# A decoder layer with two attentions and experts: cross scores, counts and value projections in another order

**Profile.** How to read it: one execution, slowest core, us unless ns; L and a number is a source line. 1 busy time by engine, 2 the same in 40 slices (tenths; PEclk the granted TensorE clock), 3 DMA queues, 4 the chain that set the end, 5 groups by cost and what they waited for, 6 DMA issues and landing times.

```text
span 2146.5 us, 36160 instructions
## 1 busy us (share of the span) xinstructions
PE 1618.2 (75%) x9826; PEld 1082.1 (50%) x9826; DVE 1478.6 (69%) x3704; ACT 1510.5 (70%) x3759; POOL 325.1 (15%) x1060
## 2 busy tenths in 40 slices
PE   3655655767787788788788887887769888888992
PEld 2433433444555455555555555555445556546892
DVE  3878988888887877768788877787773323352525
ACT  5878887878888888778788888776844333353671
POOL 1112121111111111111111111111200000031106
PEclk8777877879989999989899999898878898899996
DMA  3000000000000000100100001000000024211334
GB/s 101 14 11 8 25 10 9 16 19 19 18 27 17 18 14 16 31 16 16 33 16 19 16 16 33 14 16 18 9 9 13 18 71 153 84 57 32 95 92 130
DMA packets 58276, 72.44 MB, mean 34 GB/s; under 512 B 6288, under 2 KB 51088, under 8 KB 57744
## 3 DMA queue, kind: packets, MB, share of 16 engines
q1 hardware_dynamic: 54928, 61.11, 9.2%
q0 software_dynamic: 3072, 8.39, 1.3%
HBM read 50.47 MB, written 19.01 MB: 32 GB/s over the span
## 4 chain that ended last, share of the span: by engine, by line
PE 38%; issue 27%; DVE 23%; ACT 6%; POOL 3%; DVEq 2%; DMA 1%; POOLq 0%; SPq 0%; ACTq 0%
PE sc L585 6%; PE os_ps L599 6%; PE pt L591 5%; PE bank_b L765 4%; DVE next L1093 4%; PE ox_ps L599 3%; DVE below L1082 3%; DVE neg_max L1140 3%; DVE ps_sb L1131 2%; PE sc L839 2%; PE bank_a L576 2%; PE bank_a L575 2%; POOL y_pick L548 1%; DVE below L1090 1%; PE bank_a L609 1%
## 5 line engine op out<-in xcount | busy, mean ns | idle before, releaser
L871 ACT ACTIVATE side_unused<-s_sb,neg_cut 128x512 bf16<-128x512 f32 x512 | 366.2, 736 | 0.2 <-POOL neg_cut L470 0.2
L894 ACT ACTIVATE px_sb<-sc,neg_max 128x512 f32<-128x512 f32 x256 | 174.4, 692 | 193.2 <-DVE neg_max L1140 193.2
L1140 DVE TENSOR_REDUCE neg_max<-sc 128x1 f32<-128x512 f32 x256 | 164.4, 683 | 208.2 <-PE sc L585 208.0
L1131 DVE SCALAR_TENSOR_TENSOR ps_sb<-s_sb,found,ps_sb 128x512 f32<-128x512 f32 x256 | 181.4, 745 | 120.9 <-issue 87.7
L863 ACT ACTIVATE s_sb<-sc 128x512 f32<-128x512 f32 x256 | 150.9, 601 | 138.6 <-PE sc L585 138.5
L591 PE MATMUL pt<-ident,ps_sb 128*128 128x128 f32 x1024 | 152.5, 293 | 97.8 <-ACT px_T L906 51.0
L599 PE MATMUL os_ps<-ps_T,vs_sb 128*64 128x256 f32 x1024 | 183.4, 520 | 35.4 <-DVE rows_ok L1112 35.4
L875 ACT ACTIVATE side<-s_sb,neg_cut 128x512 bf16<-128x512 f32 x256 | 183.8, 727 | 22.1 <-POOL neg_cut L454 22.0
L591 PEld LDWEIGHTS pt<-ident,ps_sb 128*128 128x128 f32 x1024 | 117.4, 148 | 157.3 <-issue 92.3
L906 ACT COPY px_T<-pt 128x512 f32<-128x512 f32 x256 | 139.6, 600 | 78.2 <-PE pt L591 76.7
L591 PE MATMUL pt<-ident,px_sb 128*128 128x128 f32 x1024 | 168.0, 313 | 25.9 <-ACT px_sb L894 24.6
(11 more groups left out here) (228 smaller groups left out, 3476.1 us busy)
## 6 DMA issues: line engine op xcount, KB each, us to landing
ws_pair<-w_self SPq DMA_DIRECT2D x96, 128.0 KB, 2.1
wx_pair<-w_cross SPq DMA_DIRECT2D x96, 128.0 KB, 2.0
x_pages<-blank SPq DMA_DIRECT2D x3, 1664.0 KB, 12.4
x_page<-x_pages SPq DMA_DIRECT2D x39, 128.0 KB, 2.1
y_rows<-y_page SPq DMA_DIRECT2D x39, 128.0 KB, 1.7
w_gu<-w_gate_up SPq DMA_DIRECT2D x8, 512.0 KB, 4.7
x_T<-xT SPq DMA_DIRECT2D x4, 512.0 KB, 4.0
x_res<-x SPq DMA_DIRECT2D x4, 512.0 KB, 3.9
```

Source lines behind the costliest of these rows:

```text
L871: ins = nc.scalar.activation(side_unused[:, i, :], s_sb[:, j, i, :], ACT.Sign, bias=neg_cut[:, j, c, i:i + 1], scale=1.0, accum_out=sides[ ...
L894: nc.scalar.activation(px_sb[:, k, :], sc[h][:], ACT.Exp, bias=neg_max[:, k:k + 1], scale=1.0, accum_out=sumx[:, pair % 2, at:at + 1]).the ...
L1131: nc.vector.scalar_tensor_tensor(out=ps_sb[:, i, :], in0=s_sb[:, g % RING, i, :], scalar=found[:, g % RING, 1, i:i + 1], in1=ps_sb[:, i, : ...
L1140: nc.vector.tensor_reduce(neg_max[:, k:k + 1], sc[h][:], AX.X, ALU.max, negate=True).then_inc(max_ready, 1)
```

**Timings so far.**

- median of 3 runs: 2151.51 us (2146.79 to 2153.34)
- the profiled execution's own time: 2148.26 us
- its span: 2146.5 us
- TensorE (PE) busy: 1618.2 us, 75%
- ScalarE (ACT) busy: 1510.5 us, 70%
- VectorE (DVE) busy: 1478.6 us, 69%
- GpSimd (POOL) busy: 325.1 us, 15%
- 800 to 1000 us: PE, ACT, DVE busy: 163.31, 158.13, 153.01 us of 200
- 1600 to 1700 us: PE, ACT, DVE busy: 84.94, 41.08, 37.44 us of 100
- chain that ended last: PE 38%, issue 27%, DVE 23%, ACT 6%

**Computes.**

```python
# self attention: only the 51 highest scores of a row are kept
dots = einsum('bhid,bhjd->bhij', q, k) * 256 ** -0.5
thresh = top_k(dots, 51)[0][..., -1:]
attn = softmax(where(dots >= thresh, dots, mask_value))
x = layernorm(x + merge(attn @ relu(v)) @ W_out.T + b_out)
# cross attention: keys and values from a context of width 192
sim = einsum('bhid,bhjd->bhij', x @ w_q, context @ w_k) * 64 ** -0.5
x = layernorm(x + merge(softmax(sim) @ (context @ w_v)) @ w_o + b_o)
# experts: 2 of 8 for each token
probs = softmax(x @ gate_w.T); two highest, normalised
x = layernorm(x + sum_e routed_e * ((silu(gate_e) * up_e) @ down_e))
```

**Modification.** TensorE: in each step the first cross scores go ahead of the weighing of self values and of the spreading of the inverse sums, and those two swap places. The value projection does the first halves of all four token tiles, then the second halves. ScalarE: the third counts of score tiles 2 and 3 of group p-2 come in step p, behind the copies of the next group's first scores; they stood at the end of step p-1. The copy of the high part of the cross keys goes ahead of the second cross exponentials. VectorE: the search below the cut in tiles 2 and 3 goes ahead of the low part of the queries. The router's first part moves by a step, and its loads go ahead of the blanking of pages.

```diff
 project_v(w, in0, in1, rows):
-                for c in range(NT):
-                    tok = slice(c * P, (c + 1) * P)
-                    nc.tensor.matmul(bank_a[:, tok], in0[:, tok], w[:, 2, 0, :], start=True, stop=False)
-                    last = nc.tensor.matmul(bank_a[:, tok], in1[:, tok], w[0:rows, 2, 1, :], start=False, stop=True)
+                for part, source in enumerate((in0, in1)):
+                    for c in range(NT):
+                        tok = slice(c * P, (c + 1) * P)
+                        last = nc.tensor.matmul(bank_a[:, tok], source[:, tok], w[0:(P, rows)[part], 2, part, :], start=(part == 0 and c == 0), stop=(part == 1 and c == NT - 1))
 TensorE, step p:
                 self_scores(p, 0)
-                if 0 <= p - SORT + 1 < B - 1:
-                    find_logits(p - SORT + 1)
                 turn_cross(p, 2 * c - 1)
+                cross_scores(p, 0)
+                (spread_self, spread_cross: unchanged, moved here)
                 if weigh is not None:
...
                     weigh_values(os_ps, vs_sb[:, weigh // 2 % 3], ps_T, weigh % 2).then_inc(pvs_done, 1)
-                (spread_self, spread_cross)
-                cross_scores(p, 0)
                 turn_self(p, 0)
...
                 turn_cross(p, 2 * c)
+                b = p - SORT + 1
+                if 0 <= b < B - 1:
...
+                    turn_rows(b, pt)
...
-                b = p - SORT + 2
+                b = p - SORT + 1
                 if 0 <= b < B - 1:
...
-                    turn_rows(b, pt)
+                    find_logits(b)
 ScalarE, step p:
                 if before is not None:
                     copy_turned_cross(2 * before + 1)
+                if soon is not None:
+                    count(soon, 2, 2)
+                    count(soon, 2, 3)
...
                     count(cut, 2, 0)
                     count(cut, 2, 1)
+                if k is not None:
+                    (kx_high: unchanged, moved here)
                 if crossing is not None:
                     exp_cross(2 * crossing + 1, 0)
                     exp_cross(2 * crossing + 1, 1)
                 if old is not None:
                     copy_turned_self(old, 2)
                     copy_turned_self(old, 3)
-                if cut is not None:
-                    count(cut, 2, 2)
-                    count(cut, 2, 3)
                 if k is not None:
-                    (kx_high)
                     act.wait_ge(qx_proj, k + 1)
                     nc.scalar.copy(qx_high[:], bank_a[:]).then_inc(qx_high_ready, 1)
                 if soon is not None:
                     exp_self(soon, 0)
                     exp_self(soon, 1)
 VectorE, step p:
+                if low is not None:
+                    next_below(low, 2)
                 if m is not None:
                     rest_of_q(bank_a, qs_low, qs_high, qks_ready, qs_high_ready, m + 1)
                 if low is not None:
-                    next_below(low, 2)
                     pick(low)
```

More of the change, by code:

```diff
@@ L399, in _ @@
                     sp.wait_ge(page_consts, 6)
+                    for b in range(B - 2):
+                        load_sorted(b)
                     for third in range(3):
@@ L403, in _ @@
                     sp.dma_start(y_rows[EARLY_PAGES * PAGE:, :].rearrange("(n p) d -> p n d", p=P), blank[:, 0:PAGES - EARLY_PAGES, :]).then_inc(blank_sent, 16)
-                    for b in range(B - 2):
-                        load_sorted(b)
                 if p == SORT:
@@ L528, in _ @@
                     nc.gpsimd.tensor_copy(steps_f[:], steps_i[:]).then_inc(page_consts, 1)
-                if p == SORT + 6:
+                if p == SORT + 7:
                     pool.wait_ge(blank_sent, 64)
@@ L699, in _ @@
                 self_scores(p, 0)
-                if 0 <= p - SORT + 1 < B - 1:
-                    find_logits(p - SORT + 1)
                 turn_cross(p, 2 * c - 1)
-                if p == SORT + 3:
+                if p == SORT + 4:
                     count_places(0, 0, EARLY)
[L705 to L712, removed]
+                cross_scores(p, 0)
                 n = spread_self(p)
@@ L727, in _ @@
                     spread_inverse(bank_a, invx[:, n % 2]).then_inc(invx_spread, 1)
-                cross_scores(p, 0)
+                if weigh is not None:
+                    for h in range(2):
+                        pe.wait_ge(turned_s[h], 2 * (weigh + 1))
+                    pe.wait_ge(vs_copied, weigh // 2 + 1)
+                    after(pe, ok_read, 2 * upto(p - 2, NG))
+                    if weigh % 2 == 0:
+                        after(pe, os_ready, weigh // 2)
+                    weigh_values(os_ps, vs_sb[:, weigh // 2 % 3], ps_T, weigh % 2).then_inc(pvs_done, 1)
                 turn_self(p, 0)
@@ L768, in _ @@
                 turn_cross(p, 2 * c)
+                b = p - SORT + 1
+                if 0 <= b < B - 1:
+                    pe.wait_ge(moe_loaded[b], 16)
+                    for h in range(2):
+                        pe.wait_ge(turned_s[h], 2 * NG)
+                        after(pe, turned_x[h], upto(2 * c + 1, 2 * NG))
+                    turn_rows(b, pt)
                 b = turning(p)
@@ L954, in _ @@
                     exp_cross(2 * crossing, 1)
-                if p == SORT + 1:
+                if p == SORT + 2:
                     route_exp(0, 0, EARLY)
@@ L979, in _ @@
                     copy_turned_cross(2 * crossing)
+                b = p - SORT + 1
+                if 0 <= b < B - 1:
+                    copy_x2(b, pt)
                 b = turning(p)
@@ L993, in _ @@
                     count(cut, 2, 1)
+                if k is not None:
+                    act.wait_ge(kx_proj, k + 1)
+                    after(act, sx_ready, TP * k)
+                    nc.scalar.mul(kx_high[:], bank_b[:], SCALE["cross"]).then_inc(kx_high_ready, 1)
                 if crossing is not None:
@@ L999, in _ @@
                     copy_turned_self(old, 3)
-                if cut is not None:
-                    count(cut, 2, 2)
-                    count(cut, 2, 3)
                 if k is not None:
-                    act.wait_ge(kx_proj, k + 1)
-                    after(act, sx_ready, TP * k)
-                    nc.scalar.mul(kx_high[:], bank_b[:], SCALE["cross"]).then_inc(kx_high_ready, 1)
                     act.wait_ge(qx_proj, k + 1)
@@ L1012, in _ @@
                     exp_self(soon, 1)
-                b = p - SORT + 2
-                if 0 <= b < B - 1:
-                    copy_x2(b, pt)
             def copy_page(g):
@@ L1401, in _ @@
                     maxima(2 * crossing)
-                if p == SORT + 1:
+                if p == SORT + 2:
                     centre(0, 0, EARLY)
-                if p == SORT + 2:
+                if p == SORT + 3:
                     rank_ties(0, EARLY)
-                if p == SORT + 3:
+                if p == SORT + 4:
                     split_choices(0, EARLY)
-                if p == SORT + 4:
+                if p == SORT + 5:
                     count_rows(0, 0, EARLY)
-                if p == SORT + 5:
+                if p == SORT + 6:
                     find_offsets(0)
                     list_experts(0)
-                if p == SORT + 6:
+                if p == SORT + 7:
                     weigh_choices(0, EARLY)
```

**Forecast.** No engine was taken as full: waits pass between engines with both attentions, and the chain runs mostly through TensorE in cross attention alone. 2151.5 - 22 - 20 - 0 = about 2110 us, range 2070 to 2150.

**Outcome.** Change in run time: -5.7%.

The changed kernel took 2029.02 us (median, 2025.56 to 2032.02) against 2151.89 us for the kernel before: a ratio of 0.943 with an interval of 0.941 to 0.945, 123 us less. The forecast was 2110 us, with a range down to 2070 us.

A forecast was written before the change was run, and what follows sets the result against it.

The forecast's parts named there:

- That cross attention's value projection lost time by alternating 128-row and 64-row matmuls: Cross value projection on TensorE: two matmuls of alternating heights take 0.84 us, against 0.45 us in self attention; grouping nearly removes this.
- That this is worth about 42 us: Grouped value projection halves: 22 us from some 22 pairs in the mixed stage, 20 us from ten in the later stage.
- That moving the counts brings the score copy 1.4 us forward: ScalarE's copy of the first scores, which the cross scores wait for, comes about 1.4 us earlier with two counts fewer in front.
- That this and the order together are worth 0 to 0.3 us a step, under 10 us in all: Steps with spreads: cross maxima and exponentials start several us earlier, TensorE's own sum stays; credited 0 in the sum.
- That TensorE stands idle where the weighing used to fill the time: Weighing now follows the cross scores, so TensorE idles for part of its old time; about 1 us in some 40 mixed steps at worst.
- The sum's terms for all other moves: Beyond the projection's 22 and 20 us the sum subtracted 0; search and key copy were not named, the router got nothing.
- Nothing for the router's moves: The router's moves were credited with no gain.

**Why the prediction was wrong.**

The forecast was a gain of 42 us, from the value projection alone; the gain was 123 us (2151.9 to 2029.0 us, ratio 0.943). **The main cause is a set of small moves that the forecast left at nothing: VectorE's search ahead of the low part of the self queries, ScalarE's earlier copy of the cross keys, and the router's moves.** The kernel with TensorE's new order and the moved counts took 2137.3 us; with these three moves added it took 2059.9 us, 77 us less; with the projection too it took 2029.0 us, 31 us less. So the gain is made up of 14 us for order and counts, 77 us for the three small moves and 31 us for the projection. In TensorE's old order it comes out alike: the counts alone gave 24 us, and projection, search, key copy and router on top of them 101 us.

Of the 77 us, 59 lie in the stage with both attentions, where the router does nothing yet. They belong to the search and the key copy together, with what the higher clock added (0.95 for 0.91 of full speed). The waits that these two moves take away were to be seen in the kernel before; of VectorE's waits with both attentions (total us, times, longest):

```profile
DVE kx_low L1150 <- ACT kx_high L1007: 57.6, 21, 4.8
...
DVE qs_low L1145 <- ACT qs_high L974: 11.1, 8, 1.5
```

The counts moved alone already brought the first down to 25.0 us, since they had stood ahead of the key copy as well. With order and counts the two came to 29.1 and 32.7 us, and with the two moves both are gone from VectorE's list.

- **That cross attention's value projection lost time by alternating 128-row and 64-row matmuls:** right. Eight matmuls that took 3.30 us took 2.14 us when the halves were grouped. With six changes of height fewer that is 0.19 us for each. Self attention's projection, which alternates between two 128-row halves, took 1.95 us in either order, so the regrouping by itself gives nothing. By the Trainium skill, "TensorEngine Tiling (Array Packing)", Key Properties, a change of tiling mode drains TensorE; the two durations agree with that if a 64-row matmul runs in another mode than a 128-row one, which the trace does not record.
- **That this is worth about 42 us:** near in the sum, partly by luck. With the projection alone the kernel took 2112 us, 43 us less by the medians and 31 us less in the profiled execution; taking it out of the changed kernel cost 31 us. With both attentions 22 us were forecast, two thirds of what 22 projections save, and it was 11 us. In cross attention alone 20 us were forecast, by taking all ten projections at the lower clock. Only four of the ten ran at it (5.86 us each), and all ten together became 16 us shorter; the stage became 20 us shorter, with the granted clock at 0.91 instead of 0.88.
- **That moving the counts brings the score copy 1.4 us forward:** right. With the counts moved alone the copy came 2.8 instead of 4.2 us into the step in every second step.
- **That this and the order together are worth 0 to 0.3 us a step, under 10 us in all:** nearly right. Together, on the kernel before, they gave 14 us, 13 of them with both attentions, which is 0.3 us for each of 41 steps. But it is the difference of two large effects. The order alone lost 56 us, as TensorE waited 100 us in front of scores, 2.5 us a time. The counts beside the new order gave 74 us, and putting them back in the changed kernel cost 72 us (2100.7 against 2029.0 us). That is no share of the gain over the kernel before: most of it only undoes what the order loses. In the old order the counts gave 24 us.
- **That TensorE stands idle where the weighing used to fill the time:** right. In the finished change the order is worth nothing: with the old order it took 2030.4 us.
- **The sum's terms for all other moves:** this is the step that failed. The sum has no term for the search and the key copy, and it put the router's moves at nothing, and gave no reason for either. In their place the runs showed the 77 us above. Put back one at a time in the changed kernel, the search cost 26 us, with VectorE again 25.9 us in front of the low part of the self queries, and the key copy cost 15 us, of uncertain size (10 us when each kernel is compared with the kernel before that was timed beside it; the search is then 22 us). How the 59 us divide between the two, and how much of them is clock, stays open.
- **"Nothing for the router's moves":** wrong by some 20 us. The four steps in which the router's rows are turned, from one cross value projection to the second one after it, took 83.9 us before and 86.8 us with order and counts; with everything but the projection they took 66.7 us. Of this difference of 20 us the key copy has about 2, by the kernel with it put back. The moves had no run of their own. The trace of the kernel before shows what they remove: TensorE stood 6.22 us in front of the router's logits and 4.04 us for a load of rows.

```profile
1814.95 3.58 PE L669 MATMUL os_ps<-gw,x_T 128*128 128x8 f32 x16 [6.22 <-ACT x_T L913]
...
1837.29 0.43 SPq L347 DMA_DIRECT2D xk<-x_rows  x1
...
1840.92 1.37 PE L661 MATMUL pt<-ident,xk 128*128 128x128 f32 x8 [4.04 <-DMA xk<-x_rows]
```

The load was issued at 1837.29, in the same step in which its rows were turned. In the changed kernel the rows are turned a step later than the load is issued, the logits waited 0.5 us in all in this stage, and no wait for such a load is left among TensorE's. The clock differs there too: in 1813 to 1859 us of the kernel before the granted clock was 0.69, and in 1711 to 1738 us of the changed kernel, in about the same steps, it was 0.94. What of the 20 us is waiting and what is clock stays open.

**What to carry to other kernels.**

Give every part of a diff a term of its own, the small ones too, and look for it in the waits of the kernel before. VectorE's 57.6 us in front of the cross keys stood in that list, next to a move that copies these keys earlier, and the search, the key copy and the router's moves together gave more (77 us) than order, counts and projection (45 us).

An order on one engine can only be judged together with the engine that releases it: the same order lost 56 us before the counts had moved, and cost nothing in the finished kernel. So what a part costs when it is put back is not its share of the gain. The counts cost 72 us when put back beside the new order, and gave 24 us on the kernel before. Build the change up from the kernel before as well as down from the finished one.

**What the runs showed of the hardware.**

- Matmuls of 128 and of 64 rows in turn cost 0.19 us for each change of height at the full clock (granted clock 1.00 in 1000 to 1015 us of the kernel before): 3.30 us for eight that alternate and 2.14 us for the same eight grouped. At a granted clock of 0.50 (1.2 GHz) eight that alternate took 5.86 us.
- The granted clock differed between kernels on the same matmuls: in cross attention alone it was 0.88 before, 0.91 with the projection alone, 0.92 with all but the projection and 0.96 with the whole change. In the stage in front of both attentions it fell from 0.78 to 0.74 with the whole change, and that stage took 6.5 us longer. So not all of the later stage's 50 us need be work or waiting that was taken away. What made the clock rise was not isolated.
